# Attention's projection pieces dealt out to other head steps

### What is the reference?

```
c_kv = x @ W_kv_down                       # x is layer-normalised, 512 x 256
k_rope = rotary(c_kv @ W_k_rope);  q_rope = rotary(x @ W_q_rope)
k, v, q = c_kv @ W_k_up, c_kv @ W_v_up, x @ W_q      # 16 heads of 16
scores = (q k^T + q_rope k_rope^T) / sqrt(48), causal
out = softmax(scores) v, heads joined, @ W_o
```

### What does the change do?

The tables deal the same pieces to other turns. The second query projection goes from turns (1, 0) and (1, 1) to (1, 1) and (2, 0), the first value projection from step 2 to step 3, the two transposes of the input from step 8 to step 9, and the two halves of the down-projection from step 9 to step 10. So steps 1 to 3 have one piece each, step 8 has none, and steps 9 and 10 have two. The copies on ScalarE follow, and VectorE's second part of the query projection goes from step 2 to step 3.

```diff
-        LATE = {(1, 0): (U_Q1, 0), (1, 1): (U_Q1, 1), (2, 1): (U_V[0], 0), (6, 1): (U_V[1], 0)}
-        EARLY = {(8, 0): (U_XT[0], 0), (8, 1): (U_XT[1], 0), (9, 0): (U_CKV, 0), (9, 1): (U_CKV, 1),
+        LATE = {(1, 1): (U_Q1, 0), (2, 0): (U_Q1, 1), (3, 1): (U_V[0], 0), (6, 1): (U_V[1], 0)}
+        EARLY = {(9, 0): (U_XT[0], 0), (9, 1): (U_XT[1], 0), (10, 0): (U_CKV, 0), (10, 1): (U_CKV, 1),
                  (11, 0): (U_QKR, 0), (11, 1): (U_QKR, 1), (13, 0): (U_Q0, 0), (13, 1): (U_Q0, 1),
                  (14, 1): (U_K[0], 0), (15, 1): (U_K[1], 0)}
-        LATE_COPY = {(1, 2): U_Q1, (2, 2): U_V[0], (6, 2): U_V[1]}
-        EARLY_COPY = {(8, 1): U_XT[0], (8, 2): U_XT[1], (9, 2): U_CKV, (13, 2): U_Q0, (14, 2): U_K[0], (15, 2): U_K[1]}
+        LATE_COPY = {(2, 1): U_Q1, (3, 2): U_V[0], (6, 2): U_V[1]}
+        EARLY_COPY = {(9, 1): U_XT[0], (9, 2): U_XT[1], (10, 2): U_CKV, (13, 2): U_Q0, (14, 2): U_K[0], (15, 2): U_K[1]}
...
-                                if (s, j) == (2, 0):
+                                if (s, j) == (3, 0):
                                     second_part(b + 1, U_Q1)
```

### What did one profiled run look like?

One profiled execution on the slowest core, in us unless ns is written; L12 is line 12 of the kernel. 1 busy time (PEld: TensorE's weight loads), 2 busy tenths in 40 slices (PEclk: granted clock), 3 DMA queues, 4 the chain that ended last, 5 costly groups with the idle time before them and its releaser, 6 DMA issues. The chain is left out here.

```text
span 1426.2 us, 28924 instructions
## 1 busy us (share of the span) xinstructions
PE 1254.6 (88%) x8166; PEld 753.6 (53%) x8166; DVE 1089.8 (76%) x4443; ACT 792.4 (56%) x1734; POOL 713.9 (50%) x1155
## 2 busy tenths in 40 slices
PE   5984898479999999999999999999999957884995
PEld 4663675225555555555555555555554525663773
DVE  6996788257888887878878878878876727995885
ACT  5884565115555555555555555555554526883663
POOL 2776477233544543553553544444453314774775
PEclk9998899579999999999999999999999988997998
DMA  5453564075555555556555555555555222443663
GB/s 192 153 172 129 161 192 154 30 168 162 138 134 155 160 136 159 157 135 166 150 137 164 145 144 162 142 149 156 143 145 149 61 72 91 150 139 121 189 193 97
DMA packets 151007, 205.14 MB, mean 144 GB/s; under 512 B 19946, under 2 KB 125954, under 8 KB 150722
## 3 DMA queue, kind: packets, MB, share of 16 engines
q1 hardware_dynamic: 121282, 118.04, 27.2%
q0 software_dynamic: 28416, 84.19, 23.2%
q10 hardware_dynamic: 1152, 1.07, 0.2%
HBM read 82.84 MB, written 72.13 MB: 109 GB/s over the span
## 5 line engine op out<-in xcount | busy, mean ns | idle before, releaser
L1294 ACT ACTIVATE at_probs<-bank 128x512 f32<-128x512 f32 (+1 forms) x768 | 389.8, 526 | 354.5 <-PE bank L1411 353.8
L1126 DVE CUSTOM_DVE_ANT_0 at_masked<-bank,at_causal 128x128 bf16<-128x128 f32 (+3 forms) x1024 | 460.9, 482 | 104.3 <-PE bank L1395 100.4
L1014 POOL TENSOR_SCALAR_AFFINE_SELECT at_probs<-at_probs 128x256 f32<-128x256 f32 x512 | 202.6, 420 | 440.9 <-ACT at_probs L1294 439.5
L1409 PE MATMUL bank<-at_qs,at_ks_hi 97*128 97x512 f16 (+3 forms) x1024 | 310.3, 303 | 6.6 <-ACT at_probs L1294 2.5
L1411 PE MATMUL bank<-at_qs,at_ks_lo 96*128 96x512 f16 (+3 forms) x1024 | 282.2, 301 | 0.0
L1395 PE MATMUL bank<-at_ks_hi,at_qs 96*128 96x128 f16 (+3 forms) x1024 | 267.1, 303 | 5.1 <-DVE at_nmax L1126 4.5
L687 PE MATMUL bank<-ffn_we,f_sxT 128*128 x576 | 160.6, 403 | 8.5 <-issue 6.9
L1409 PEld LDWEIGHTS bank<-at_qs,at_ks_hi 97*128 97x128 f16 x1024 | 99.3, 97 | 115.8 <-issue 49.4
L294 POOL DMA_INDIRECT routed<-f_rows,f_row_i x128 | 126.6, 989 | 61.2 <-issue 37.6
L1425 PE MATMUL bank<-at_probs,at_v 128*32 128x512 f32 (+3 forms) x2048 | 152.7, 439 | 2.5 <-POOL at_probs L1014 1.4
L1411 PEld LDWEIGHTS bank<-at_qs,at_ks_lo 96*128 96x128 f16 x1024 | 101.0, 99 | 94.4 <-issue 48.5
(11 more groups left out here) (140 smaller groups left out, 2024.7 us busy)
## 6 DMA issues: line engine op xcount, KB each, us to landing
f_srow<-routed SPq DMA_DIRECT2D x144, 130.0 KB, 2.2
at_qs<-at_rot_q POOLq DMA_DIRECT2D x64, 256.0 KB, 3.3
at_ks_hi<-at_rot_k_hi POOLq DMA_DIRECT2D x64, 256.0 KB, 4.5
at_ks_lo<-at_rot_k_lo POOLq DMA_DIRECT2D x64, 256.0 KB, 4.8
f_x<-in_x SPq DMA_DIRECT2D x16, 512.0 KB, 4.0
at_x<-x SPq DMA_DIRECT2D x16, 512.0 KB, 4.8
scratch_k_hi<-at_k_hi SPq DMA_DIRECT2D x32, 256.0 KB, 2.6
scratch_k_lo<-at_k_lo SPq DMA_DIRECT2D x32, 256.0 KB, 3.0
```

What stands on the lines that cost most here:

```text
L1014: nc.gpsimd.affine_select(out=tiles, in_=tiles, compare_op=ALU.is_ge, fill=0.0, base=0, pattern=[[0, 2], [1, P]], channel_multiplier=-1).t ...
L1126: last = nc.vector.tensor_tensor_reduce(masked[:, (p - (p > 2)) % 2, at:at + n], bank[:, at:at + n], causal[:, T - n:T], 1.0, MASKED, ALU. ...
L1294: nc.scalar.activation(probs[:, g % 2, hq, at:at + n], SC[(s + j) % 2][:, 0:n], ACT.Exp, scale=SCALE).then_inc(probs_ready, 1)
L1409: nc.tensor.matmul(bank[:, at:at + n], ks_hi[:, slot, keys], qs[:, slot, kt * P:T], start=True, stop=False)
```

### How fast was the old version?

| | |
|---|---|
| median of 3 runs | 1425.34 us (1424.83 to 1432.03) |
| profiled execution, its span | 1427.96 us, 1426.2 us |
| whole span, busy: TensorE, VectorE, ScalarE, GpSimd | 88%, 76%, 56%, 50% |
| 456 to 1060 us (attention): TensorE busy | 599.24 of 604 us, granted clock 1.00 |
| the same stretch: VectorE, ScalarE, GpSimd busy | 491.32, 338.23, 280.76 us |
| the same stretch, weight loads of L1409 waiting for ScalarE | 25.6 us, 93 times |
| the same stretch, weight loads of L1395 waiting for VectorE | 6.2 us, 12 times |
| step 9: start of the 384-column maximum matmul, start of the projection piece after it | 723.06, 723.22 us |
| step 9: start of the first score matmul, start of the first projection piece | 721.14, 721.75 us |

### Faster or slower?

Change in run time: +0.79%.

The changed kernel took 1439.07 us (median of 8 runs, 1429.28 to 1442.25) against 1427.72 us before: a ratio of 1.0079, 95% interval 1.0055 to 1.0103. It is slower by about 11 us. The profiled execution took 1439.12 us with a span of 1437.4 us.

What follows compares the result with a forecast made beforehand. TensorE was taken to bound attention. Losses of 0.4, 0.3 and 0.1 us less 0.5 us regained gave +0.3 us per sequence, about +4 us over 14 to 15 sequences: 1429 us, range 1420 to 1437.

Steps and rivals of the forecast that it cites:

- most likely no change: Whole kernel: time within 0.5% of before, chance 0.57; 0.13 for faster and 0.30 for slower by over 0.5%.
- TensorE sets the pace in attention, and no matmul goes away: Middle of attention: TensorE is the limit, busy 599 of 604 us, and the change takes no matmul away.
- The down-projection would wait for the copies: Step 10's first piece: no weighing hides the second copy of the transposed input, so TensorE waits about 0.3 us.
- Filling the empty steps 3 and 10: Steps 3 and 10: each loses about 0.25 us while empty; filling both gives back about 0.5 us per sequence.
- The emptied step 8: Step 8: loses the slack before its transpose of the maxima, as in step 12; taken as 0.4 us.
- The value copy at the end of step 3: End of step 3: the copy of the values delays step 4's first exponential by about 0.1 us.
- The sum: Per sequence: 0.4 + 0.3 + 0.1 - 0.5 = +0.3 us; over 14 to 15 sequences about +4 us.
- The strongest way to the other side: VectorE and ScalarE absorb the emptied step 8 and copy wait in slack; 0.5 us per sequence stays gained, 1418 us.

### Why was the prediction wrong?

It forecast 1429 us, within 1420 to 1437, most likely no change; measured were 1439.07 us, slower by 0.79% and outside the range. The main cause of the measured outcome is a wait of TensorE, once per sequence, in step 10: the down-projection's turn now comes 0.55 us before it can start, as ScalarE's second copy of the transposed input is not done. With the down-projection put one turn later, and all else as in the changed kernel, step 10 fell from 4.00 to 3.39 us, the sequence from 53.68 to 53.07 us (before: 52.94), and the time to 1430.12 us, where the kernel before took 1429.77 us in the runs beside it (ratio 1.0010, 0.9991 to 1.0029). With the two transposes and their copies put back into step 8 instead, step 10 took 3.38 us and the time was 1430.05 us.

- **TensorE sets the pace in attention, and no matmul goes away: right.** It is busy 593.61 of 604 us after the change at the same granted clock of 1.00, with the same 8166 matmuls in the program. What it lost are gaps.
- **The down-projection would wait for the copies, since no weighing lies between them any more, by about 0.3 us: right mechanism, half the size.** This is the term that failed most; it measured 0.63 us. The prediction counted from the start of the weighing, and the copy ended 0.80 us behind it. Less the 0.6 us of a score and a maximum this is 0.2; it took 0.3. But a transpose of the maxima and a short wait precede the weighing, and neither stands between step 9 and step 10; there the copy ends 1.01 us behind the place where the next score starts (729.00 to 730.01). The score and the maximum before the piece do take 0.60 us, so 0.41 remain. From the end of the copy to the start of the matmul another 0.14 us pass (730.01 to 730.15), and the first half of the down-projection holds up the next score 0.08 us longer than the second half does; both were left out. Where the 0.08 come from is open. The Trainium skill says in "PSUM — Partial Sum Buffer", section "Engine vs sequencer instructions", that matmuls start and complete in program order. The trace agrees: the exponential that the next score needs ended at 729.52, and the score came behind the waiting down-projection, at 731.09.
- **Filling the empty steps 3 and 10 would give back 0.5 us: half right.** Filling step 10 gave back its gaps of 0.24 us (0.19 and 0.05 before). Filling step 3 gave nothing in sum: with only the pieces of steps 1 to 3 moved, the sequence took 53.06 us, 0.12 more than before. The gaps moved to the turn before step 3 (0.25 us) and into its first turn (0.16 us). The reading missed that the filling counts by turns and not by steps: a score needs the exponential of two turns back, and where that is one of 512 columns and no piece stands in the two turns between, ScalarE comes too late. Where it is one of 256 columns the same lack costs nothing by itself: between the last turn of step 13 and the second of step 14 no piece stands either, and no gap shows. This is read from the places of the gaps, not tested by a run of its own.
- **The emptied step 8 would lose 0.4 us: right direction, too much, and through other waits.** It lost 0.25 us: without its two transposes, 0.44 us each, it would have taken 5.03 - 0.88 = 4.15 us, and it took 4.40. The prediction went by step 12, where the maximum behind the transpose of the maxima waits for VectorE. In step 8 the transpose and this maximum come without a gap. Instead the score before them comes 0.14 us later behind ScalarE's exponentials, and the weighing 0.11 us later, behind the output sum on VectorE.
- **The value copy at the end of step 3 would delay step 4 by 0.1 us: nearly right.** Step 4 took 4.35 us instead of 4.29, and the gap before its last score grew from 0.30 us (703.37 to 703.67 in the trace before) to 0.35 (709.31 to 709.66).
- **The sum.** Forecast was +0.3 us a sequence. Measured are +0.63 (wait) + 0.25 (step 8) - 0.24 (step 10 filled) + 0.12 (steps 1 to 5) = +0.76 us, and 53.68 - 52.94 is 0.74. So the forecast had the wait 0.33 us too small and steps 1 to 5 about 0.27 us too cheap (0.25 given back less 0.1 for the value copy, where 0.12 was lost); the loss in step 8, which it had 0.15 us too large, hid a part of both. The moves in steps 8 to 10 act in 14 sequences and those in steps 1 to 5 in 15, so they make 14 x 0.62 + 15 x 0.12 = 10.5 us of the measured 11.35 us (the interval of the ratio holds 7.9 to 14.7 us). The rest was not followed further.
- **The time before.** The forecast was added to 1425.34 us, the median of three runs; over eight runs the median is 1427.72. So 2.4 of the 10 us between forecast and result come from there and not from the change.
- **The strongest way to the other side, that slack would absorb the wait and the emptied step, did not come about:** TensorE has no slack behind step 10 in which to win the time back; steps 11 to 15 take the same times as before to 0.01 us.

### What carries over to other kernels?

When a piece of work moves, look at what stood between its producer's copy and its consumer, and count that distance in the new order, from the end of the last matmul that feeds the copy to the start of the consumer; that a long matmul group hid a copy at no cost, and no longer does, can't be seen in the diff. If the distance is too short, one more turn between copy and use can be enough: here it won back 0.61 us of a sequence's 0.74, though with little to spare: the copy ended 0.19 us before the consumer started, and the hand-over had taken 0.14. Where a bound engine works through its list in order, look at each turn and at the engine that it waits for, not only at the sum of a step; here one filled step brought nothing, as the gaps only moved.

### What did the runs show of the hardware?

Attention repeats to 0.01 us from sequence to sequence, while whole runs of one kernel spread by about 13 us (1429.28 to 1442.25). So a difference of 0.12 us per sequence is plain in one trace, where ten timed runs give only an interval of 0.9989 to 1.0027.

Busy time of TensorE can hide more waiting than the idle column shows: the down-projection that started 0.55 us late, at 730.15, shows 0.39 us of idle, and the score that came 0.25 us late at 705.58 shows none. The Trainium skill says in "Perfetto Trace Analysis", section "Tensor Engine Instruction (MATMUL, LD_WEIGHTS)", that the end of a matmul in the profile is an estimate and not a measurement; these two places fit that, and the distance of starts is the safer reading.
